# Self attention begun inside the attention before it, its round reordered, and the last two attentions' preparation moved

## The diff under test

- `Wide` ends its own loop after step 18. At step 16 the projections of the self attention's first batch go to four banks of accumulators at once, with their copies, the split of q and k, and the first two head spreads on GpSimd; at steps 17 and 18 the value tile is set up and the first values are formed. Steps 19 to 21 of `Wide` (the last residual sum, two layernorms, two transposes) run inside the self attention's round 1; round 0 is gone. The last two transposes use bank 7.
- Within a round the order changes: `natural(4)` and the third and fourth projection move up by one step, `natural(1)` comes before `out`, `pv(1)` goes behind `project(1)`, the split of the next q comes after group 2 of the maxima instead of group 3, and the normalised rows' scaling comes earlier. The split q has four buffers instead of two.
- Layer 2: GpSimd zeroes `v_all` before the first gathers of `pool_back`.
- Layer 3: VectorE zeroes `v_all` inside the loop over experts (e = 2 and e = 6); the keys' two exponentials go to two places (`xnT` and `q_raw`), so the second no longer waits for the split of the first; the key products wait for the last gelu; the first four copies of returned rows are made smaller (two tiles each).

```diff
+            def k_raw_at(self, part):
+                return q_raw if part == self.parts - 1 else xnT[:, :]
+
+            def dve_zero(self, v, e):
+
+                if e == 2:
+                    v.memset(self.v_all[:, 4:8, :, :], 0.0)
+                if e == 6:
+                    v.memset(self.v_all[:, 0:4, :, :], 0.0).then_inc(self.s.v_zeroing, 1)
...
+                p.wait_ge(s.w_in, 16 * self.q0 + 16)
+                for sm, value in self.keys_after:
+                    p.wait_ge(sm, value)
+                for t_ in range(4):
+                    p.matmul(ps[:, 2 + t_, :], self.wk[:, t_, :], K("ctxT2")[:, :, 0, :], start=True, stop=True).then_inc(s.k_raw, 1)
                 for sm, value in self.pe_after:
                     p.wait_ge(sm, value)
-                p.wait_ge(s.w_in, 16 * self.q0 + 16)
-                for t_ in range(4):
-                    p.matmul(ps[:, 2 + t_, :], self.wk[:, t_, :], K("ctxT2")[:, :, 0, :], start=True, stop=True).then_inc(s.k_raw, 1)
...
                     if part > 0:
-                        a.wait_ge(s.k_split, self.q0 + part)
+                        for sm, value in self.act_after:
+                            a.wait_ge(sm, value)
                     for t_ in range(4):
                         a.wait_ge(s.k_raw, 4 * self.q0 + t_ + 1)
-                        dst = q_raw[:, 512 * t_:512 * t_ + 512]
+                        dst = self.k_raw_at(part)[:, 512 * t_:512 * t_ + 512]
...
-                    linked(v, v.tensor_scalar(q_upper.bitcast(I32), q_raw.bitcast(I32), -4096, K("split_sign")[:, 1:2].bitcast(I32),
+                    raw_k = self.k_raw_at(part)
+                    linked(v, v.tensor_scalar(q_upper.bitcast(I32), raw_k.bitcast(I32), -4096, K("split_sign")[:, 1:2].bitcast(I32),
                                               ALU.bitwise_and, ALU.bitwise_xor))
-                    v.scalar_tensor_tensor(k_split[:, part, :, :].rearrange("p t n -> p (t n)"), q_raw, K("split_all")[:, 1:2], q_upper,
+                    v.scalar_tensor_tensor(k_split[:, part, :, :].rearrange("p t n -> p (t n)"), raw_k, K("split_all")[:, 1:2], q_upper,
                                            ALU.mult, ALU.add).then_inc(s.k_split, 1)
...
-                for k in range(4):
-                    sp.dma_start(x[:, 4 * k:4 * k + 4, :], sums[:, 4 * k:4 * k + 4, :]).then_inc(s.back[k], 16)
-                    sp.dma_start(xn[:, 4 * k:4 * k + 4, :], sums1[:, 4 * k:4 * k + 4, :]).then_inc(s.back[k], 16)
+                for at, n, landed in ((0, 2, s.back[0]), (2, 2, in_x), (4, 4, s.back[1]), (8, 4, s.back[2]), (12, 4, s.back[3])):
+                    sp.dma_start(x[:, at:at + n, :], sums[:, at:at + n, :]).then_inc(landed, 16)
+                    sp.dma_start(xn[:, at:at + n, :], sums1[:, at:at + n, :]).then_inc(landed, 16)
...
                     u = e % 2
                     if e + 1 < E:
                         self.dve_rows(v, e + 1)
+                    beside(v, e)
                     v.wait_ge(self.r.fc2_done, self.n0 + e + 1)
...
+            def norm_bank(self, b):
+                return ps[:, b % 2, 256:512] if b < B - 2 else ps[:, 7, 0:256]
...
-            def units(self, body):
-
-                for t in range(2 * B + 6):
+            def units(self, body, until, beside):
+
+                for t in range(until):
+                    beside(t, True)
                     body(t)
-
-            def pe(self, p):
+                    beside(t, False)
+                return body
...
-        sq = queries_r[:, :, 0, :, :]
+        sq = lambda b: queries_r[:, b % 2, 1 - b // 2 % 2, :, :]
...
                 is_in = lambda b: 0 <= b < B
-                for i in range(B + 4):
+                for i in range(1, B + 4):
                     body(i, is_in)
...
+            def pe_first(self, p, t, first):
+
+                s = self.s
+                if t == 2 * B and first:
+                    p.wait_ge(ln_xT_done, self.before.t0 + 1)
+                    for r in range(4):
+                        p.wait_ge(self.wide.s.sub_done, 2 * B - 1 + r // 2)
+                        for n in range(2):
+                            ins = p.matmul(ps[:, 2 + r, 256 * n:256 * n + 256], K("sqp" if r < 2 else "skp")[:, 2 * (r % 2) + n, :], xnT[:, 0:TQ],
+                                           start=True, stop=True)
+                        ins.then_inc(s.qk_raw, 1)
+                if t == 2 * B + 2 and not first:
+                    p.wait_ge(s.raw_done, 1)
+                    for k in range(2):
+                        ins = p.matmul(ps[:, 2, 128 * k:128 * k + 128], xnT[:, 128 * k:128 * k + 128], K("swv"), start=True, stop=True)
+                    ins.then_inc(s.v_raw, 1)
...
+            def act_first(self, a, t, first):
+                s = self.s
+                if t == 2 * B and first:
+                    for r in range(4):
+                        a.wait_ge(s.qk_raw, r + 1)
+                        a.activation(raw[:, 512 * r:512 * r + 512], ps[:, 2 + r, :], ACT.Copy).then_inc(s.raw_done, 1)
+                if t == 2 * B + 2 and not first:
+                    self.act_values(a, 0, ps[:, 2, 0:256])
...
+            def dve_first(self, v, t, first):
+                s = self.s
+                if t == 2 * B and not first:
+                    self.dve_split(v, 0, 0, 0, sq(0).rearrange("p t q -> p (t q)"))
+                    self.dve_split(v, 0, 1, 1, kp)
+                if t == 2 * B + 1 and not first:
+                    v.memset(values, 0.0).then_inc(s.ones, 1)
+                    v.wait_ge(s.ones, 1)
+                    for lower in range(2):
+                        at = 129 * lower + 16
+                        ins = v.memset(values.rearrange("p u c (h n) -> p (u c h) n", h=2)[:, :, at:at + 97:32], 1.0)
+                    ins.then_inc(s.ones, 1)
+
+            def pool_first(self, g, t, first):
+                if t == 2 * B and not first:
+                    for t_ in range(2):
+                        self.pool_mask(g, 0, t_)
+
+            def pool_mask(self, g, n, t_):
+                s = self.s
+                g.wait_ge(s.split_done, 2 * n + 2)
+                if n >= 1:
+                    g.wait_ge(s.s_done, NG * (n - 1) + 2 * t_ + 2)
+                g.tensor_tensor(skblk[:, 4 * t_:4 * t_ + 4, :], kp[:, SK * t_:SK * t_ + SK].unsqueeze(1).to_broadcast([128, 4, SK]),
+                                K("quad_mask").unsqueeze(2).to_broadcast([128, 4, SK]), ALU.mult).then_inc(s.kblk_done, 1)
 
...
-                            wait(p, s.v_done, min(i, B))
+                            wait(p, s.v_done, min(i, B) if i > 1 else 0)
...
                             back(o, i, is_in)
                         if g == 3:
+                            if i == 1:
+                                p.wait_ge(ln_x_done, self.before.r0 + B)
                             if is_in(n):
                                 natural(n, 0)
                             if is_in(o):
                                 heads(o, i, is_in)
                             if is_in(b):
                                 pv(b, 0)
+                            if is_in(n):
+                                natural(n, 1)
                             if is_in(o):
                                 out(o)
-                            if is_in(n):
-                                natural(n, 1)
+                        if i == 1 and g == 4:
+                            self.wide.pe_tail(2 * B + 3)
+                            p.wait_ge(ln_xT_done, self.before.t0 + B - 1)
+                        if i == 1 and g == 6:
+                            p.wait_ge(s.raw_done, 4 * i + 2)
+                            self.wide.pe_tail(2 * B + 5)
                         if g == 4 and is_in(i):
                             wait(p, ln_x_done, self.ln.r0 + o + 1 if is_in(o) else 0)
                             wait(p, ln_xT_done, self.ln.t0 + i - 3 if is_in(i - 4) else 0)
                             project(i, 0)
                         if g == 5:
-                            if is_in(b):
-                                pv(b, 1)
                             if is_in(n):
                                 natural(n, 2)
                             if is_in(i):
                                 project(i, 1)
-                        if g == 6 and is_in(n):
-                            natural(n, 3)
+                            if is_in(b):
+                                pv(b, 1)
+                        if g == 6:
+                            if is_in(n):
+                                natural(n, 3)
+                            if i == 1:
+                                p.wait_ge(ln_xT_done, self.before.t0 + B)
+                            if is_in(i):
+                                project(i, 2)
                         if g == 7:
+                            if is_in(n):
+                                natural(n, 4)
                             if is_in(b):
                                 pv(b, 2)
```

(103 more changed lines are left out.)

35 lines of the change are left out of this document (16 added, 19 removed).

## The program it belongs to

```python
x = x + L0_xattn(layernorm(x), ctx)        # 16 heads of 8, 64 context keys
x = x + L0_ffn(layernorm(x))               # 8 experts, best 2 of each row, with a capacity
x = x + L1_xattn(layernorm(x), ctx, mask)  # 16 heads of 64: "Wide"
x = x + L1_ffn(layernorm(x))               # self attention, layernorm, 8 experts, layernorm
x = x + L2_xattn(layernorm(x), ctx)        # 16 heads of 8, biases
x = x + L2_ffn(layernorm(x))               # each of 8 experts picks 256 rows of 2048
x = x + L3_xattn(layernorm(x), ctx)        # exp(z), exp(-z) as features of q, k and v
x = x + L3_ffn(layernorm(x))               # ternary weights

# the self attention of L1_ffn, H = 16 heads of 8, per batch of 256 rows:
q, k, v = (split_heads(x @ W) for W in (Wq, Wk, Wv))
scores = einsum('bhqd,bhkd->bhqk', q, k) / sqrt(8)
ctx = einsum('bhqk,bhkd->bhqd', softmax(scores), v)
out1 = layernorm(x + (ctx @ Wo + bo), ln1_g, ln1_b)
```

## The kernel as it stood

| | before |
|---|---|
| time, median of 3 | 1220.19 us (1218.03 to 1222.47) |
| the profiled execution's own time | 1218.27 us |
| its span in the profile | 1216.5 us |
| TensorE matmuls busy | 883.6 us (73%) |
| VectorE busy | 674.6 us (55%) |
| ScalarE busy | 505.1 us (42%) |
| GpSimd busy | 531.2 us (44%) |
| chain that ended last, by engine | TensorE 50%, VectorE 23%, issue 10%, GpSimd 6%, ScalarE 6%, DMA 4% |

### Its profile

One profiled execution on the slowest core, in us unless ns is written; L12 is line 12 of the kernel. 1 busy time (PEld: TensorE's weight loads), 2 busy tenths in 40 slices (PEclk: granted clock), 3 DMA queues, 4 the chain that ended last, 5 costly groups with the idle time before them and its releaser, 6 DMA issues.

```text
span 1216.5 us, 17418 instructions
## 1 busy us (share of the span) xinstructions
PE 883.6 (73%) x5755; PEld 689.4 (57%) x5755; DVE 674.6 (55%) x1521; ACT 505.1 (42%) x1068; POOL 531.2 (44%) x632
## 2 busy tenths in 40 slices
PE   4896599986997699999864999047771166378885
PEld 2674499754665466666543998036650055257763
DVE  2674524487675556666616443567757812356642
ACT  2574055564444154454330554034552022345542
POOL 3352244485464234444421543685535147534420
PEclk8898599988999799999975999558895579679997
DMA  5000254110000000000004222100004222300001
GB/s 211 2 14 22 89 187 107 50 42 22 1 1 25 0 1 5 5 5 6 9 10 162 61 65 49 30 26 10 1 1 150 63 65 38 78 1 2 1 1 35
DMA packets 42662, 50.30 MB, mean 41 GB/s; under 512 B 8000, under 2 KB 35776, under 8 KB 42192
## 3 DMA queue, kind: packets, MB, share of 16 engines
q1 hardware_dynamic: 35152, 37.59, 9.3%
q0 software_dynamic: 7424, 11.61, 4.5%
HBM read 36.43 MB, written 12.75 MB: 40 GB/s over the span
## 4 chain that ended last, share of the span: by engine, by line
PE 50%; DVE 23%; issue 10%; POOL 6%; ACT 6%; DMA 4%; POOLq 0%; DVEq 0%; SPq 0%; ACTq 0%
PE ps L1168 6%; PE ps L1181 6%; PE ps L638 3%; PE ps L1965 3%; PE ps L1976 3%; PE ps L680 2%; PE ps L1979 2%; DVE nmax L2187 2%; PE ps L626 2%; PE ps L1993 2%; PE ps L682 2%; PE ps L2009 2%; PE ps L703 2%; DVE queries_r L2155 1%; DVE nmax L765 1%
## 5 line engine op out<-in xcount | busy, mean ns | idle before, releaser
L1206 ACT ACTIVATE big<-ps,big 128x128 f32<-128x128 f32 x320 | 91.2, 368 | 114.8 <-PE ps L1168 114.8
L1122 POOL DMA_INDIRECT kblk<-rows,idx x80 | 82.3, 1028 | 128.5 <-PE ps L1152 70.0
L2220 POOL TENSOR_TENSOR keys_r<-big,cw 128x1024 fp32r<-128x1024 f32 x32 | 63.7, 1996 | 104.2 <-PE ps L1979 90.8
L2187 DVE TENSOR_REDUCE nmax<-ps 128x2 f32<-128x512 f32 x128 | 82.1, 683 | 43.4 <-PE ps L1965 42.4
L1168 PE MATMUL ps<-kblk,big 128*128 128x128 f32 x640 | 90.4, 286 | 4.0 <-issue 1.9
L349 POOL TENSOR_SCALAR rstd<-mv 128x2 f32<-128x2 f32 x48 | 11.3, 236 | 187.7 <-DVE mv L344 187.0
L1181 PE MATMUL ps<-big 128*128 128x128 f32 (+1 forms) x640 | 86.8, 279 | 0.8 <-DVE kblk L1251 0.4
L1168 PEld LDWEIGHTS ps<-kblk,big 128*128 128x128 f32 x640 | 81.0, 198 | 8.2 <-issue 6.2
L2110 ACT ACTIVATE big<-ps 128x1024 f32<-128x1024 f32 x64 | 64.6, 1023 | 47.8 <-PE ps L1979 47.8
L1181 PEld LDWEIGHTS ps<-big 128*128 128x128 f32 x640 | 78.8, 194 | 1.3 <-issue 0.6
L638 PE MATMUL ps<-xnT,big 128*128 128x256 f32 x192 | 61.1, 447 | 15.4 <-ACT big L720 8.6
(11 more groups left out here) (332 smaller groups left out, 2289.7 us busy)
## 6 DMA issues: line engine op xcount, KB each, us to landing
big<-in_experts SPq DMA_DIRECT2D x24, 578.0 KB, 5.9
results<-kblk SPq DMA_DIRECT2D x80, 64.0 KB
cw<-in_cols SPq DMA_DIRECT2D x1, 2143.0 KB, 14.3
big<-in_xw SPq DMA_DIRECT2D x3, 704.0 KB, 4.1
pT<-in_wide_w SPq DMA_DIRECT2D x1, 2048.0 KB, 9.2
kblk<-rows,idx POOLq DMA_INDIRECT x80, 2.6
x<-in_x SPq DMA_DIRECT2D x1, 1024.0 KB, 7.8
choice_sums_odd<-xn SPq DMA_DIRECT2D x1, 1024.0 KB, 15.7
```

What stands on the lines that cost most here:

```text
L1122: g.indirect_dma_start(tok_x[:, b % 4, :], None, self.rows, bass.IndirectOffsetOnAxis(ap=idx[:, b:b + 1], axis=0), bounds_check=N - 1, oob ...
L1206: ins = a.activation(tok_h[:, b % 2, c, :], ps[:, 2 + b % 2, 128 * c:128 * c + 128], self.gelu, bias=self.slot(b).bias1[:, c:c + 1])
L2187: v.tensor_reduce(nmax[:, n % 2, k, 2 * g:2 * g + 2], ps[:, k, :].rearrange("p (h k) -> p h k", h=2), X_AXIS, ALU.max, negate=True).then_i ...
```

## Forecast, written ahead of the run

It took three seams between stages, where the chain runs through engines while TensorE waits, and the self attention's rounds, with TensorE nearly full, as the bound. Gains of 15, 8, 8 and 7 sum to 38: 1220 less 38 is 1182 us, range 1164 to 1203.

## On the chip

Change in run time: -3.5%.

| | before | after |
|---|---|---|
| time, median of 4 | 1221.01 us (1218.03 to 1222.47) | 1177.86 us (1175.42 to 1182.38) |
| ratio | | 0.9646, 95% interval 0.961 to 0.9681 |
| the profiled execution's own time | 1218.27 us | 1182.38 us |
| its span in the profile | 1216.5 us | 1180.6 us |
| mean granted clock of TensorE | 0.852 | 0.864 |

The kernel is 43 us faster. (The kernel before was run once more beside it; that gives its median of four.) The two spans differ by 35.9 us only: the profiled execution of the changed kernel was the longest of its four, that of the kernel before near its shortest.

What follows compares the result with a forecast made beforehand.

Steps and rivals of the forecast that it cites:

- The beginning of the self attention: From Wide's last residual sum to the first natural scores: scores start 17 us earlier, 2 given back for Wide's last steps; 15 us.
- The rounds: Self attention's rounds: splitting q one group earlier shortens the maxima's wait at a round's end; 1 us in seven rounds, 7 us.
- Layer 2: Last of the first gathers to first reciprocal root: with zeroing and keys' split done earlier, root follows gathers directly; 8 us.
- Layer 3: Returns' request to VectorE's first added rows: splits begun at about 1038 end near 1045, about when rounds' first rows arrive; 8 us.
- The way to a slower end: Reordered rounds starve ScalarE's exponentials or splits hit GpSimd's spreads more, over 5.5 us in seven rounds; near 1223; slower 0.03.
- the other three terms: The gains forecast outside the rounds: 15 us at the self attention's beginning, 8 in layer 2, 8 in layer 3.

## Looking back

### Why the prediction was nearly right

The kernel fell from 1221.0 to 1177.9 us, ratio 0.9646, where 1182 us were forecast. The cause is that waits in four places were taken off the path, while the engines' work stayed about the same. Between the two traces, the beginning of the self attention gives 13.8 us, its seven rounds 9.5, the preparation of layer 3's attention 6.9 and that of layer 2's 6.1. Each was undone alone on the chip, and each time the trace lost about that much: 12.9, 10.9, 6.9 and 6.1 us. (Of the 10.9 about 1.5 came with a lower clock in one more round.) The times rose by 13.8, 15.6, 10.6 and 6.6 us, the last of them within the noise.

**The beginning of the self attention: forecast 15, measured 13.8.** The step was that the natural scores would wait mainly for `Wide`'s last residual sum and start 17 us earlier, less 2 for `Wide`'s last steps inside the round. They started 0.06 us after that sum, counted from `Wide`'s last scores 15.9 us earlier, and the stretch from there to the first row maxima grew by 2.1. What the forecast lacked is that the sum itself would come 3.5 us later, 1.8 of it because GpSimd's small steps on the way to it took longer beside the new splits on VectorE (0.94, 1.26 and 0.77 us instead of 0.72, 0.20 and 0.24), and 1.6 because TensorE's last products of `Wide` then ran at a mean granted clock of 0.73 instead of 1.00 (6.28 us instead of 4.64 with the transposes ahead of them). Those products were slow in all six traces with the early beginning; what made the clock fall there the traces do not show. With the same work in the same four banks issued only behind `Wide`'s steps, 12.9 us were lost again and the kernel took 1190.6 us; so the place in the queue carries the gain. The four banks alone kept 0.9 us net: they shortened the way from the sum to the natural scores from 19.4 to 15.1 us, and 3.5 went to longer stretches before and behind it. Whether the early place works through one bank no run shows.

**The rounds: forecast 7, measured 9.5.** The step was 1 us in each round from splitting q one group earlier; it was 1.3 us. The mechanism held. What the forecast did not name is why the split was so long: before, the program let the split and GpSimd's last head spread wait for the same scores, and in all six rounds that have a split they started within 0.1 us of each other; the split took 2.80 us and the spread 2.42. Now the split takes 1.64 and the spread 1.90. GpSimd's scaling of the rows, which the new order puts beside it, goes with the last 0.36: with the scaling back at the round's end the split took 1.28. Early split alone, in the old order: 25.03 us a round, against 26.09 before and 24.79 with both. New order alone, with the late split: 26.89 us a round, and the kernel took 1201.9 us. So the early split gives 1.06 us of the 1.3, close to the forecast's 1, and the order, which the forecast priced at nothing, 0.24 and only together with the early split. How much of the 1.06 is the shorter split and how much its earlier place no run separates. With both put back a middle round took 26.09 us again, and the kernel 1193.1 us. (All these rounds are at a granted clock of 1.00.) The Trainium skill ("SBUF — State Buffer", section "Who interferes with whom") says that a VectorE instruction with two inputs in SBUF contends with a GpSimd instruction that reads SBUF. The trace agrees: the split's second operation, which has two inputs in SBUF, took 2.80 us beside the spread and 1.28 apart from it.

**Layer 2: forecast 8, measured 6.1.** The root did follow the gathers directly, as forecast. The step that was off is that the gathers would end as early as before: two of them, beside the keys' split that moved to them, took 1.86 and 2.08 us instead of 1.01, and the last ended 2.2 us later after the last expert row. With the zeroing put back behind the gathers the wait of 6.51 us came back, and all eight first gathers took about 1.0 us. The kernel then took 1186.9 us, 6.6 more, which the spread of its executions does not set apart from nothing.

**Layer 3: forecast 8, measured 6.9.** The splits left the path as forecast: they end 11.4 us after the last expert row, just where they were put, and VectorE then waits 2.4 us for the rows. But the forecast had the rows asked for as early as before, and the scatters ahead of the request, 1.55 us each, took 2.18 and 3.44 beside the split, which moved the request back by 2.6 us. With the whole preparation put back, the stretch took 20.66 us again, exactly as in the kernel before, the scatters 1.55, and the kernel 1187.9 us. The Trainium skill ("SBUF — State Buffer", section "SBUF: two separate sides") says that GpSimd cannot write the descriptors of its transfers while a VectorE operation in a two-port mode holds the port pair they share. The trace fits that for a scatter beside the splits' one-input operation alone: it took 2.18 us instead of 1.55 and ended 0.09 us after the operation; which mode that ran in no row here tells. It shows more than the sentence says: a gather begun inside the splits' two-input operation took 2.08 us instead of 1.01.

**The way to a slower end** was rounds that starve the exponentials or collide more often. It went the other way in the kernel as changed: fewer collisions. It is real in part, though: with the new order and the late split a round took 0.8 us more than before, at equal clock. Its price in the forecast is off: 5.5 us in each of seven rounds is 38.5, which on top of 1182 gives 1220.5 and on top of the other three terms alone 1227.5, and not 1223.

**What stays open.** The terms sum to 38 in the forecast and to 36.3 in the traces, where the medians differ by 43. The profiled executions were the longest of the changed kernel and nearly the shortest of the old one, 4.5 us above and 2.7 below their medians; no part of the change was found to which these 7 us belong. Four of the undone kernels were also slower in their medians than the undone stretch accounts for: the old rounds by 4.7 us and layer 3's old preparation by 3.7, both less than the 6 us that their intervals reach to either side; the new order with the late split by about 9, and the early split in the old order by about 10. Of executions without a trace only the mean clock is known, and among those of one kernel the slower ones mostly had the lower one (1185.4 us at 0.865 and 1195.2 at 0.858 in the last).

### What to carry to other kernels

Where the chain runs through several engines between two stages, queue the next stage's first work inside the last steps of the one before, as soon as its inputs exist: that was worth more than any reordering inside the rounds. Work moved off the path lands beside something: look up in the timeline what runs there, and subtract what the neighbours lose (here 2.2 us for the gathers ahead of layer 2 and 2.6 for the scatters ahead of layer 3, each against a forecast of 8). A wait that is later than it needs to be can cost twice, once for itself and once because the same event starts another engine's work that then collides, as the split and the head spread did here (2.80 us instead of 1.28).

### What the hardware showed

- Starting an indirect transfer on GpSimd was slowed by VectorE's work in SBUF, with one input and with two. A gather took 1.01 us alone. One begun inside a one-input bitwise operation of 1.29 us, and running on beside the next, took 1.86; one begun inside a two-input operation of 2.35 us took 2.08. Each ended 0.9 us after the operation in which it began. In five other traces the same two gathers took 1.39 and 2.84 us and ended 0.1 and 0.9 us after it. A scatter took 1.55 us alone, 2.18 beside a one-input operation, and 3.44 when it began inside a two-input operation and ran on beside a one-input one.
- A two-input operation of VectorE and a two-input operation of GpSimd on 128x1024 float32 each took longer side by side: 2.80 us instead of 1.28, and 2.42 instead of 1.90.
- The granted clock differed between rounds of the same work in the same execution. A middle round cost 1.5 us more where it was 0.94 than where it was 1.00, in the old kernel (27.58 and 26.09) as in the changed one (26.30 and 24.79), with TensorE over 90% busy at both values. Which rounds it took differed from kernel to kernel; what made it fall between them the traces do not show.
